# The residual add after the first attention's output projection, moved from VectorE to ScalarE and GpSimd

## The edit

After the output projection of tile `it - 3`, ScalarE now computes `tanh_g * pP + gbo` into a new SBUF tile `o`, and GpSimd adds `o` to `x`. VectorE's `scalar_tensor_tensor` and the scaling of `wT[:, 3]` by the gate are gone. The k projection waits for ScalarE's read of `pP` where it waited for VectorE's. On VectorE the transpose of v stands ahead of `largest(3)`, and `bn_stats` comes one iteration later and two maxima earlier.

```diff
@@ prepare, vector
             dve.tensor_tensor(a0.gbo[:, :], a0.bias[:, 3:4], sh.tanh_g[:, 0:1], ALU.mult)
-            dve.wait_ge(a0.w_ready, 1)
-            dve.tensor_scalar(a0.wT[:, 3, :], a0.wT[:, 3, :], sh.tanh_g[:, 0:1], None, ALU.mult)
@@ first_attention, gpsimd
                 if live(0):
+                    if past(0, 4):
+                        pool.wait_ge(added, it - 3)
                     pool.wait_ge(vT_ready, it + 1)
...
-            over_tiles(pool, body, 0, 0)
+                if live(-3):
+                    t = it - 3
+                    pool.wait_ge(out_copied, t + 1)
+                    pool.wait_ge(spread, Q4 * (it + 1) if live(0) else Q4 * N)
+                    xt = sh.x[:, t, :]
+                    pool.tensor_tensor(xt, xt, o[:, :], ALU.add).then_inc(added, 1)
+            over_tiles(pool, body, 0, 3)
@@ first_attention, tensor
                         if live(-3):
-                            pe.wait_ge(added, it - 2)
+                            pe.wait_ge(out_copied, it - 2)
                         pe.matmul(pP[:, :], wT[:, 1, :], ctx[:, s, :], start=True, stop=True).then_inc(k_done, 1)
@@ first_attention, scalar
                 copy_den((2, 3))
+                if live(-3):
+                    t = it - 3
+                    act.wait_ge(out_done, t + 1)
+                    if past(-3, 1):
+                        act.wait_ge(added, t)
+                    act.activation(o[:, :], pP[:, :], ACT.Identity, scale=sh.tanh_g[:, 0:1], bias=gbo[:, :]).then_inc(out_copied, 1)
                 soft(3)
@@ first_attention, vector
-                largest(3)
                 if live(0):
...
                     dve.transpose(vT[:, :, :, :].rearrange("p j r d -> p (j r d)"), v[:, :]).then_inc(vT_ready, 1)
-                if live(-3):
-                    t = it - 3
-                    dve.wait_ge(out_done, t + 1)
-                    dve.scalar_tensor_tensor(sh.x[:, t, :], pP[:, :], gbo[:, :], sh.x[:, t, :], ALU.add, ALU.add).then_inc(added, 1)
+                largest(3)
+                if live(-4):
+                    dve.wait_ge(added, it - 3)
+                    dve.bn_stats(sh.stats[:, it - 4, :], sh.x[:, it - 4, :])
...
                 largest(5)
-                if live(-3):
-                    dve.wait_ge(added, it - 2)
-                    dve.bn_stats(sh.stats[:, it - 3, :], sh.x[:, it - 3, :])
...
-            over_tiles(dve, body, 0, 3, reach=2)
+            over_tiles(dve, body, 0, 4, reach=2)
```

More of the change, by code:

```diff
@@ L438, in first_attention @@
         den, rec, yraw, yn = sb("den", [P, D]), sb("rec", [P, D]), sb("yraw", [P, D]), sb("yn", [P, D])
+        o = sb("o", [P, D])
         pP = pb("pP", [P, D])
@@ L445, in first_attention @@
             sem(n) for n in ("scored", "maxed", "lowered", "exped", "flipped", "weighed"))
-        y_copied, den_copied, inverted, normed, out_done, added = (
-            sem(n) for n in ("y_copied", "den_copied", "inverted", "normed", "out_done", "added"))
+        y_copied, den_copied, inverted, normed, out_done, out_copied, added = (
+            sem(n) for n in ("y_copied", "den_copied", "inverted", "normed", "out_done", "out_copied", "added"))
         block = c.enter_context(nc.Block())
```

## The computation

```python
def _L0_xattn_ref(x, cond, Wq, bq, Wk, bk, Wv, bv, Wo, bo):
    q, k, v = pointwise(Wq, bq, x), pointwise(Wk, bk, cond), pointwise(Wv, bv, cond)
    k, v = pad(k), pad(v)                      # window of 16 along T
    idx = jnp.arange(T)[:, None] + jnp.arange(W)[None, :]
    dots = jnp.einsum('bhdt,bhdtw->bhtw', qh, k_win) * scale
    attn = jax.nn.softmax(dots, axis=-1)
    out = jnp.einsum('bhtw,bhdtw->bhdt', attn, v_win)
    return pointwise(Wo, bo, out.reshape(B, C, T))

x = x + jnp.tanh(g_xattn[0]) * _L0_xattn_ref(_layernorm(x), ctx_4096, ...)
x = x + jnp.tanh(g_ffn[0]) * _L0_ffn_ref(_layernorm(x), ...)
...
```

## The kernel as it stood

| what | us |
| --- | --- |
| median of 3 runs (lowest, highest) | 981.36 (977.89, 987.46) |
| the profiled execution's own time | 977.89 |
| its span | 976.2 |
| PE busy | 843.7 (86%) |
| DVE busy | 730.5 (75%) |
| ACT busy | 583.9 (60%) |
| POOL busy | 135.1 (14%) |

### Profiler output for the unedited kernel

The page is one execution under the profiler, slowest core; times in us unless marked ns, Lnnn a source line. Parts: engine busy times, 40 slices in busy tenths (PEclk is TensorE's granted clock), DMA queues, the critical chain, the costliest instruction groups (busy, mean ns, idle before and its releaser), DMA issues. The chain is left out here.

```text
span 976.2 us, 17875 instructions
## 1 busy us (share of the span) xinstructions
PE 843.7 (86%) x6500; PEld 631.1 (65%) x6500; DVE 730.5 (75%) x1368; ACT 583.9 (60%) x1129; POOL 135.1 (14%) x137
## 2 busy tenths in 40 slices
PE   0468999999999972999995798899999999959995
PEld 0256777777777651555562676777877787748984
DVE  6567788888888787799986577777767777745577
ACT  0975787788778764888884354555555455535300
POOL 5015233232232220000000310000100010000000
PEclk9879999999999985999998799999999999977598
DMA  8600000000000002300000700000000000000013
GB/s 309 234 12 12 23 13 12 21 11 11 21 11 11 2 1 67 66 1 0 0 0 1 138 12 11 11 23 11 11 11 21 11 11 1 1 0 1 1 44 129
DMA packets 20142, 31.44 MB, mean 32 GB/s; under 512 B 5184, under 2 KB 6336, under 8 KB 20096
## 3 DMA queue, kind: packets, MB, share of 16 engines
q1 hardware_dynamic: 19600, 30.76, 10.4%
q10 hardware_dynamic: 336, 0.07, 0.0%
q0 software_dynamic: 160, 0.00, 0.0%
HBM read 26.63 MB, written 4.19 MB: 32 GB/s over the span
## 5 line engine op out<-in xcount | busy, mean ns | idle before, releaser
L492 PE MATMUL a_pM<-a_KM,a_QD 128*128 128x192 f32 x512 | 113.8, 345 | 1.8 <-PEq L89 1.1
L479 POOL TENSOR_TENSOR a_VM<-a_vT,ones 32x544 f32<-32x544 f32 x64 | 87.2, 1362 | 188.0 <-PE a_pY L517 125.1
L665 DVE TENSOR_REDUCE a_nmax<-a_pM 128x8 fp32r<-128x384 f32 x128 | 69.3, 542 | 56.8 <-PE a_pM L494 56.6
L517 PEld LDWEIGHTS a_pY<-a_ET,a_VM 128*64 128x64 f32 x2176 | 73.8, 140 | 47.7 <-issue 46.8
L492 PEld LDWEIGHTS a_pM<-a_KM,a_QD 128*128 128x128 f32 x512 | 81.8, 189 | 15.5 <-issue 8.9
L568 ACT ACTIVATE a_E<-a_pM 128x384 f32<-128x384 f32 x128 | 62.9, 492 | 43.3 <-PE a_pM L501 42.5
L1170 PE MATMUL a_pE<-a_QT,a_KB 128*128 128x256 f32 x256 | 83.4, 408 | 5.3 <-DVE a_nmaxT L1359 5.3
L517 PE MATMUL a_pY<-a_ET,a_VM 128*64 128x48 f32 (+2 forms) x2176 | 86.7, 227 | 0.6 <-ACT a_yraw L593 0.6
L673 DVE STREAM_TRANSPOSE a_ET<-a_E 128x1024 f32<-128x1024 f32 x64 | 78.1, 1221 | 0.0
L1363 DVE RECIPROCAL a_rec<-a_den 128x512 f32<-128x512 f32 x16 | 53.6, 3350 | 27.3 <-ACT a_den L1292 27.3
L1174 PE MATMUL a_pE<-a_nmaxT,a_sel 128*128 128x128 f32 x256 | 67.6, 346 | 0.0
(11 more groups left out here) (309 smaller groups left out, 1880.9 us busy)
## 6 DMA issues: line engine op xcount, KB each, us to landing
a_ctx<-in_ctx SPq DMA_DIRECT2D x32, 256.0 KB
x<-in_x SPq DMA_DIRECT2D x4, 1024.0 KB, 9.3
out<-x SPq DMA_DIRECT2D x16, 256.0 KB, 2.0
w_raw_down<-in_L_ffn_w_down SPq DMA_DIRECT2D x4, 688.0 KB, 13.9
w_raw_gate<-in_L_ffn_w_gate SPq DMA_DIRECT2D x1, 2560.0 KB, 18.7
w_raw_up<-in_L_ffn_w_up SPq DMA_DIRECT2D x1, 2560.0 KB, 17.1
f0w<-in_L_ffn_codes SPq DMA_DIRECT2D x4, 512.0 KB, 9.0
a_wq_in<-in_L_xattn_Wq SPq DMA_DIRECT2D x1, 1024.0 KB, 5.7
```

Of the source, the lines that this page charges most:

```text
L479: pool.tensor_tensor(VM[rows, a, :, :, 0, n, :], vT[rows, :, :, :], ones, ALU.mult).then_inc(spread, 1)
L492: pe.matmul(p[:, i, :, :], QD[:, a, t, :, :].rearrange("p n t -> p (n t)"), KM[:, a, :, TB * t:TB * t + W0], start=(i == 0), stop=False, s ...
L517: mm = pe.matmul(pY[a][r // 2][rows, lo:hi], VM[:, a, j, r, :, :, :].rearrange("p e n d -> p (e n d)"), ET[:, r, at:at + hi - lo], start=( ...
L665: dve.tensor_reduce(nmax[:, m, :], pM[m % NBM][:, :, :, :].rearrange("p i r c -> p (i r) c"), AX.X, ALU.max, negate=True).then_inc(maxed, 1)
```

## On the chip

Run time went up by 1.1%.

The changed kernel takes 994.20 us (median of 10 runs, 989.08 to 995.05), the kernel before 982.98 us (10 runs, 977.89 to 987.75). The ratio on record is 1.0106, with a 95% interval of 1.0083 to 1.0131: slower by about 11 us, and by 8 to 13 within that interval.

What follows compares the result with a forecast made beforehand. TensorE was taken to bound the first attention's loop. Stalls of 9.5 us, plus 1.6 us at the end with about as much returned, were summed as +9 us, 981.4 to about 990; predicted 989.5 us, range 979 to 997.

Steps and rivals of the forecast that it cites:

- TensorE sets the pace of the loop and VectorE's relief buys next to nothing: First attention's loop: TensorE busy 17.20 of 17.50 us, so sparing VectorE 0.75 us per tile gains next to nothing.
- The read ends 0.79 us after TensorE's turn, 12 times, 9.5 us: Before the k projection, iterations 3 to 14: ScalarE's late read of pP stalls TensorE 0.79 us each, 9.5 us in all.
- Nothing later in the iteration gives it back: Rest of each iteration: the stall isn't recovered, since ScalarE's waits there follow TensorE's own steps.
- The end: a longer chain for the last tile, paid back by VectorE's freedom: Loop's end: last tile's ScalarE and GpSimd chain adds 1.6 us; VectorE not waiting for output projections returns as much.
- the sum put everything outside iterations 3 to 14 and the end at nothing: Whole kernel: the sum is +9 us, 981.4 to about 990, with no term for the opening or later stages.
- The rival: Loop and drain: queue and pipelined matmuls hide the late read, shorter VectorE work closes gaps, about 978 us; faster by over 1%: 0.07.

## Looking back

### Why the prediction was right, and where its sum fell short

**The main cause.** The change made the kernel 1.1% slower (994.20 against 982.98 us) because TensorE's k projection has to wait in each of 12 iterations for ScalarE to read the output projection out of the one PSUM tile that all projections share. ScalarE does so behind its second pair of denominator copies, 1.5 us after the product is there. The price is 0.87 us per iteration (18.81 us from one q projection to the next, against 17.94 without the wait), over 12 iterations 10.4 us. With that read alone moved ahead of those copies, and all work the same, the kernel took 982.89 us; with it moved back by one exponential, 1003.98 us; with the read left late and the k projection put behind 0.91 us of other matmuls, 984.79 us.

**TensorE sets the pace of the loop and VectorE's relief buys next to nothing.** Mostly right. VectorE had 14.40 us of work in a stretch of 17.50 us. But without the stall the changed kernel's iteration is 17.94 us against 18.07 before, so 0.13 us per iteration, 1.6 us in all, was given back. The changed order of VectorE alone left it at 18.07; that it is VectorE's relief which gives the 0.13 us isn't shown. The Trainium skill, "Perfetto Trace Analysis", section "Optimizing Scalar/DVE Operations", says that handing work from VectorE to ScalarE or GpSimd may make sense where VectorE is saturated. The trace agrees as far as it goes: VectorE wasn't, and the handing over brought little.

**The read ends 0.79 us after TensorE's turn, 12 times, 9.5 us.** The mechanism, the 12 iterations and the operation's length were right: 0.78 us foreseen from a like ScalarE operation, 0.777 measured. The stall was sized at 0.79 and its price is 0.87 us. The read does end 0.79 us after the turn, at 225.04 us where the weight load's idle time began at 224.25. The sum let TensorE go on at that moment, but the weight load started 0.11 us later, at 225.15. With the 0.13 us given back, the loop grew by 0.74 us per iteration, 8.8 us in all.

**Nothing later in the iteration gives it back.** Right. Doubling the stall added its full size again: 0.85 us per iteration more, 9.8 us more in the time.

**The end: a longer chain for the last tile, paid back by VectorE's freedom.** Right in kind. From the end of the last output projection's matmul to the next stage's first operation it was 1.83 us and is 3.19, so 1.4 us where 1.6 was foreseen; GpSimd's add took 1.27 us, not the 1.56 taken from another add of this size. In the drain 2.0 us came back, where 1.6 had been put down as an estimate without working, so its nearness is luck. Net -0.6 us against 0 foreseen.

**The step that fell short: the sum put everything outside iterations 3 to 14 and the end at nothing.** Its terms add to 9.5 us, which it called +9, and it then named 989.5 us; measured are 11.2 us more and 994.20. The terms that it had come to 8.8 - 0.6 = 8.2 us in the traces. The profiled executions show 1.0 us more before the first q projection of the loop, 2.6 us more between the first two q projections and 1.3 us more in the stages behind the change; with the 8.2 that is, but for rounding, the 13.0 us by which the spans of this one pair differ.

Of these, 0.6 us are traced to the change. The transpose of v now stands ahead of the maxima of step 3. With that order alone put into the kernel before, VectorE's two copies that fill the tile `VM` with ones, once per run in the first iteration, took 4.6 us from start to end instead of 3.6. The maxima behind them come later, and TensorE waits for them. The kernel before, then the changed kernel with the early read, whose clock was 1.00 in this iteration as well:

```profile
78.34 0.43 PE L501 MATMUL a_pM<-a_nmax,a_identR 128*128 128x384 f32 x1 [1.55 <-DVE a_nmax L665]
79.02 0.43 PE L508 MATMUL a_pM<-a_nmax,a_identR 128*128 128x384 f32 x1 [2.13 <-DVE a_nmax L683]
```

The wait grew by 0.58 us, and the time between the first two q projections from 15.74 to 16.33.

The rest of the opening's 2.6 us stays open. The profiled changed kernel took 18.32 us there. Its TensorE clock was granted at 0.50, that is 1.2 GHz, from 66 to 72 us and again from 84 to 86 us, where the kernel before had 0.90 in 66 to 70 and then 1.00. Four of the six profiled kernels showed the low clock at the start of the loop, among them the kernel before with only the new order. That one took 18.16 us there, and its time over ten runs was 983.45 us all the same, a ratio of 1.0003 that is uncertain by 0.3%. No trace has the old order at the low clock, so it isn't known what the clock alone costs there, nor whether the change brings it.

The kernel before itself has a median of 982.98 over ten runs, not the 981.36 of the first three, and that is another 1.6 us between the forecast and the measured time. With a forecast of 0.8% the chances stood at 0.50 for within 1% and 0.43 for slower by over 1%; measured is 1.1%, with 0.8 to 1.3% in the interval, so the likelier of the two didn't come.

**The rival**, that TensorE's queue and the pipelined matmuls hide the late read, for about 978 us, fell: the timeline shows the weight load idle for 0.90 us and the matmul for 0.63 us, and the price, 0.87 us by the length of an iteration, is close to the idle time of the weight load.

### What to carry to other kernels

When an operation that frees a shared buffer moves to another engine, compare two times in the trace of before: when the next user's turn comes, and when the new engine's own program reaches the operation. The busy shares of the engines say nothing on it; here ScalarE was 80% busy and the place within its program was worth 11 to 21 us. The fix cost no work here (982.89 us, with the same operations): read the shared tile first and do the copies that TensorE isn't waiting for afterwards, or give the waiting engine other work ahead of the wait.

### What the runs showed of the hardware

**VectorE copies beside GpSimd.** A VectorE copy of 128x2176 f32 within SBUF took 1.25 us when it began before GpSimd's elementwise operations, and 2.27 to 2.43 us when it began while one of them ran. GpSimd's operations (32x544 f32) took 2.21 to 2.27 us when they began beside such a copy, and 1.32 to 1.34 us when they began first or alone. They took turns: in the changed kernel the ends alternate, GpSimd at 77.48 us, VectorE 78.63, GpSimd 79.81, VectorE 80.96, GpSimd 82.15, each 1.15 to 1.19 us after the other engine's. The Trainium skill, "SBUF — State Buffer", section "SBUF: two separate sides", says that a GpSimd instruction and a VectorE one that needs the pair of ports they share hold it as an exclusive lock to their end, while the other waits. The traces agree: the one that began first kept its length, and the other ended one turn behind it. That it is the ports that they take turns at, no run here isolates.

**A gap left open.** In the kernel before, ScalarE's first read of the k projection started 0.52 us after the exponential ahead of it; in the changed kernel and in its three variants it was 0.39 us, from iteration 3 on, and 0.52 before that. The 0.13 us are as much as the iteration gained. The order of VectorE alone doesn't bring them, and what does wasn't tried.
